# Attention with a null key: its value taken out of the values once per batch and added back as a constant row

### What does this kernel compute?

```python
def _L0_attn_ref(x, Wq, Wkv, null_kv, Wout):
    q = (x @ Wq).reshape(b, n, HEADS, DIM_HEAD).transpose(0, 2, 1, 3) * scale     # 16 heads of 64
    kv = x @ Wkv
    kv = jnp.concatenate([jnp.broadcast_to(null_kv, (b, 1, DIM_HEAD)), kv], axis=1)
    sim = jnp.einsum('bhid,bjd->bhij', q, kv)
    sim = jnp.where(causal_mask, mask_value, sim)
    attn = jax.nn.softmax(sim.astype(jnp.float32), axis=-1)
    out = jnp.einsum('bhij,bjd->bhid', attn, kv.astype(jnp.float32))
    return out.transpose(0, 2, 1, 3).reshape(b, n, HEADS * DIM_HEAD) @ Wout

x = x + 0.5 * _L0_ffn_ref(_layernorm(x), ...)
x = x + _L0_attn_ref(_layernorm(x), ...)
x = x + 0.5 * _L0_ffn_ref(_layernorm(x), ...)
```

### Which lines change?

With the null value subtracted from every value, the weighted sum of the others lacks exactly the null value once, since the probabilities of a row, that of the null key included, add up to one. So each head's output has the same vector added. `values_out` (a copy by ScalarE) becomes `values_in` (a subtraction by VectorE); `p0`, its transposes and its copies are gone; the last product of the output projection takes a tile of ones, filled once, where it took `p0_T`. One more load brings the null value onto all partitions at the start.

```diff
+        null_row = sb("null_row", [P, AD])
+        ones = sb("ones", [AH, P])
-        p0 = sb("p0", [P, B, NT, AH])
-        p0_T = sb("p0_T", [AH, T])
...
+            sp.dma_start(null_row[:, :], a_null.unsqueeze(0).broadcast_to([P, AD])).then_inc(aw_loaded, 16)
...
+            nc.gpsimd.memset(ones[:, :], 1.0)
...
-                    pool.wait_ge(aw_loaded, 16 * 5)
+                    pool.wait_ge(aw_loaded, 16 * 6)
...
-            def values_out(b):
-                act.wait_ge(av_done, b + 1)
-                nc.scalar.activation(av[:, b, :, :].rearrange("p t d -> p (t d)"), ps[:, PV_BANK, :], ACT.Copy).then_inc(av_ready, 1)
...
-            def p0_evac(b, h, bank):
-                act.wait_ge(p0T_done, 2 * b + h + 1)
-                if b and h == 0:
-                    act.wait_ge(ay_done, 2 * b)
-                nc.scalar.activation(p0_T[:, h * HALF:(h + 1) * HALF], ps[0:AH, bank, :], ACT.Copy).then_inc(p0T_ready, 1)
...
-                            if turn and t - 1 in P0_STEPS:
-                                p0_evac(b - 1, P0_STEPS.index(t - 1), PV_BANK)
...
-            def a_recip(pg, b, pl, t):
-
-                qh, hh, qt = STEPS[t]
+            def values_in(b):
+
+                dve.wait_ge(av_done, b + 1)
+                nc.vector.tensor_tensor(av[:, b, :, :], ps[:, PV_BANK, :].rearrange("p (t d) -> p t d", d=AD),
+                                        null_row[:, :].unsqueeze(1).broadcast_to([P, NT, AD]), ALU.subtract).then_inc(av_ready, 1)
+
+            def a_recip(pg, t):
+
                 dve.wait_ge(a_exp, NS * pg + t + 1)
                 nc.vector.reciprocal(a_rsum[:, t:t + 1], a_sum[:, t:t + 1]).then_inc(a_rsum_ready, 1)
-                dve.wait_ge(a_rsum_ready, NS * pg + t + 1)
-                nc.vector.tensor_tensor(p0[:, b, qt, bass.ds(2 * pl + hh, 1)], a_probs[:, t % RING, 0:1], a_rsum[:, t:t + 1],
-                                        ALU.mult).then_inc(p0_ready, 1)
...
+                    if (pair, t) == (0, 15):
+                        values_in(1)
...
                     for h in range(2):
                         keys_in(0, h)
+                    values_in(0)
                 finish(ph * B + 1, 1)
...
-            def p0_transposes(b, h, bank):
-
-                if h == 0:
-                    pe.wait_ge(p0_ready, NS * PAIRS * (b + 1))
-                for t in range(4):
-                    ins = nc.tensor.transpose(ps[0:AH, bank, t * P:(t + 1) * P], p0[:, b, 4 * h + t, :], ident[:, :])
-                ins.then_inc(p0T_done, 1)
...
-                    ins = nc.tensor.matmul(ps[:, bank, t * C:(t + 1) * C], p0_T[:, tok], null_out[:, :], start=False, stop=True)
+                    ins = nc.tensor.matmul(ps[:, bank, t * C:(t + 1) * C], ones[:, :], null_out[:, :], start=False, stop=True)
...
-                            if turn and t in P0_STEPS:
-                                h = P0_STEPS.index(t)
-                                if h == 0:
-                                    pe.wait_ge(pv_bank_free, 2 * pg + 2)
-                                else:
-                                    pe.wait_ge(p0T_ready, 2 * (b - 1) + 1)
-                                p0_transposes(b - 1, h, PV_BANK)
                             if turn and t in Y_STEPS:
                                 g = Y_STEPS.index(t)
                                 if g == 0:
-                                    pe.wait_ge(p0T_ready, 2 * b)
+                                    pe.wait_ge(pv_bank_free, 2 * pg + 2)
...
-                pe.wait_ge(a_exp, NS * (pg + 1))
-                for h in range(2):
-                    p0_transposes(B - 1, h, 2 + h)
                 gates(2 * B, B, 0)
-                pe.wait_ge(p0T_ready, 2 * B)
                 pe.wait_ge(pv_bank_free, 2 * (pg + 2))
                 outputs(B - 1, 0, 0)
```

More of the change, by code:

```diff
@@ L185, in build @@
         a_rsum_ready = sem("a_rsum_ready")
-        p0_ready = sem("p0_ready")
         a_normed = sem("a_normed")
@@ L191, in build @@
         apv_done = sem("apv_done")
-        p0T_done = sem("p0T_done")
-        p0T_ready = sem("p0T_ready")
         null_done = sem("null_done")
@@ L259, in build @@
         V1_TURN = (4, 5, 8, 9)
-        P0_STEPS = (12, 13)
         Y_STEPS = (13, 14)
@@ L699, in attention @@
                     query_0(0, 0, h)
-                values_out(0)
                 def second_batch(pair, t):
@@ L706, in second_batch, with body @@
                         norm_T_half(B + 1, 1, (t - 7) // 2, PV_BANK)
-                    if (pair, t) == (0, 15):
-                        values_out(1)
-                def body(b, pl, switch, first, last):
+                def body(b, pl, first, last):
                     for k in range(2):
                         pg = b * PAIRS + pl + k
-                        turn = switch and k == 0
                         for t in range(NS):
@@ L726, in attention @@
                 for b in range(B):
-                    body(b, 0, b > 0, b == 0, False)
+                    body(b, 0, b == 0, False)
                     for i in range(1, PAIRS // 2 - 1):
-                        body(b, i * 2, False, False, False)
-                    body(b, PAIRS - 2, False, False, b == B - 1)
+                        body(b, i * 2, False, False)
+                    body(b, PAIRS - 2, False, b == B - 1)
                 for t in range(NS - A_LAG, NS):
@@ L735, in attention @@
                 norm_T(2 * B, 0, 5)
-                for h in range(2):
-                    p0_evac(B - 1, h, 2 + h)
                 hidden(B)
@@ L1047, in body @@
                             if t >= 2:
-                                a_recip(pg, b, pl + k, t - 2)
+                                a_recip(pg, t - 2)
                             elif not (first and k == 0):
-                                a_recip(pg - 1, *before, NS + t - 2)
+                                a_recip(pg - 1, NS + t - 2)
                             if t - 1 == V0_STEPS[-1] and not (first and k == 0):
@@ L1065, in attention @@
                 for t in range(NS - 2, NS):
-                    a_recip(pg, B - 1, PAIRS - 1, t)
+                    a_recip(pg, t)
                 o_evac(pg, PAIRS - 1, 0)
```

### Where does the old version spend its time?

One profiled execution on the slowest core, in us unless ns is written; L12 is line 12 of the kernel. 1 busy time (PEld: TensorE's weight loads), 2 busy tenths in 40 slices (PEclk: granted clock), 3 DMA queues, 4 the chain that ended last, 5 costly groups with the idle time before them and its releaser, 6 DMA issues. The chain is left out here.

```text
span 1383.6 us, 29418 instructions
## 1 busy us (share of the span) xinstructions
PE 1263.4 (91%) x9584; PEld 524.8 (38%) x9584; DVE 1114.2 (81%) x1937; ACT 907.2 (66%) x1879; POOL 296.4 (21%) x520
## 2 busy tenths in 40 slices
PE   4599999999979999999989999999868999999996
PEld 2122222222245555554565555555642222222222
DVE  6899999999876777777734777776668999999997
ACT  3189999988845555555533555555325999998894
POOL 4300000002003333333312333333232000000100
PEclk9689999999979999999999999999977999999998
DMA  4611122452110000000000000000043212236322
GB/s 104 209 45 55 52 62 66 93 81 78 32 35 18 18 18 18 18 18 18 18 18 18 18 18 18 18 16 1 1 137 104 63 52 54 59 77 102 71 55 61
DMA packets 53797, 69.85 MB, mean 50 GB/s; under 512 B 21264, under 2 KB 31440, under 8 KB 53712
## 3 DMA queue, kind: packets, MB, share of 16 engines
q1 hardware_dynamic: 53712, 68.75, 20.2%
HBM read 37.79 MB, written 22.54 MB: 44 GB/s over the span
## 5 line engine op out<-in xcount | busy, mean ns | idle before, releaser
L920 DVE TENSOR_REDUCE neg_max<-ps 128x1 f32<-128x1024 f32 x512 | 591.6, 1217 | 26.0 <-PE ps L1194 24.0
L756 ACT ACTIVATE arena<-ps 128x512 f32<-128x512 f32 x1024 | 545.4, 597 | 86.2 <-PE ps L1209 74.0
L1209 PE MATMUL ps<-arena 50*128 50x512 bf16 x1024 | 324.2, 389 | 15.9 <-ACT arena L756 9.9
L992 DVE TENSOR_REDUCE a_neg_max<-ps 128x1 f32<-128x129 f32 (+7 forms) x256 | 193.5, 756 | 166.3 <-PE ps L1332 164.0
L1225 PE MATMUL ps<-arena 128*32 128x256 f32 (+1 forms) x3584 | 317.3, 426 | 8.5 <-ACT arena L756 3.1
L1194 PE MATMUL ps<-arena 48*128 48x512 bf16 x1024 | 299.3, 398 | 15.0 <-DVE neg_max L920 14.0
L591 POOL TENSOR_SCALAR arena<-arena,a_rsum 128x128 f32<-128x128 f32 (+7 forms) x256 | 192.1, 750 | 416.0 <-DVE a_rsum L998 415.6
L676 ACT ACTIVATE arena<-ps,a_neg_max 128x129 f32<-128x129 f32 (+7 forms) x256 | 189.7, 741 | 73.3 <-DVE a_neg_max L992 72.8
L684 ACT ACTIVATE arena<-ps 128x128 f32<-128x128 f32 (+1 forms) x192 | 87.2, 454 | 203.8 <-PE ps L1345 203.8
L1326 PE MATMUL ps<-arena 64*128 64x321 f32 (+7 forms) x512 | 194.7, 459 | 11.7 <-ACT arena L676 9.5
L1328 PE MATMUL ps<-arena 64*128 64x128 f32 (+6 forms) x512 | 198.0, 467 | 0.0
(11 more groups left out here) (117 smaller groups left out, 850.4 us busy)
## 6 DMA issues: line engine op xcount, KB each, us to landing
arena<-stack_dram SPq DMA_DIRECT2D x128, 192.0 KB, 3.3
stack_dram<-arena SPq DMA_DIRECT2D x48, 256.0 KB, 3.6
o_dram<-arena SPq DMA_DIRECT2D x32, 256.0 KB, 2.1
arena<-arena SPq DMA_DIRECT2D x32, 256.0 KB, 3.4
arena<-o_dram SPq DMA_DIRECT2D x30, 256.0 KB, 4.2
arena<-max_dram SPq DMA_DIRECT2D x256, 1.0 KB
x<-in_L_attn_x SPq DMA_DIRECT2D x2, 512.0 KB, 5.1
max_dram<-max_T SPq DMA_DIRECT2D x64, 8.0 KB, 1.6
```

The source lines that it names most:

```text
L756: nc.scalar.activation(probs[:, t, :], ps[:, EXP_BANK[t], :], ACT.Exp, scale=F_SCALE).then_inc(probs_ready, 1)
L920: nc.vector.tensor_reduce(neg_max[:, g, t:t + 1], ps[:, bank:bank + 2, :].rearrange("p a b -> p (a b)"), AX, ALU.max, negate=True).then_in ...
L992: nc.vector.tensor_reduce(a_neg_max[:, t:t + 1], a_region(t), AX, ALU.max, negate=True).then_inc(a_max, 1)
L1209: ins = nc.tensor.matmul(ps[:, bank, :], stack[rows, g, 1, kt * P:(kt + 1) * P], stack[rows, g, 0, h * HALF:(h + 1) * HALF], start=True, s ...
```

### What were the times without the change?

| what | us |
|---|---|
| time, median of 3 runs | 1378.17 (1377.01 to 1380.99) |
| span of the profiled execution | 1383.6 |
| TensorE matmuls busy in that span | 1263.4 (91%) |
| VectorE busy | 1114.2 (81%) |
| ScalarE busy | 907.2 (66%) |
| GpSimd busy | 296.4 (21%) |

### Did it help?

The kernel needs nearly the same time, 0.42% less.

| | before | after |
|---|---|---|
| time, median of 20 runs each, us | 1379.29 (1373.63 to 1386.03) | 1374.46 (1370.34 to 1376.47, without one run) |
| ratio to before, 95% interval | | 0.9958 [0.9946, 0.9971] |
| span of the profiled execution, us | 1383.6 | 1370.0 |
| VectorE busy, us | 1114.2 | 1076.4 |
| TensorE matmuls busy, us | 1263.4 | 1253.3 |

The ratio is 5.8 us of 1379.3 (4.0 to 7.5); the medians differ by 4.8 us. One of the 20 runs of the kernel after took 1665.3 us at a mean granted clock of 0.65 and is not in the ratio. The two profiled spans differ by 13.6 us, more than twice what the runs do. The profiled execution of the kernel before was one of its slowest: of 44 other executions of it, run beside the experiments, only two had a span longer than its 1383.6 us. So a difference of the spans has to be split before it is believed.

A forecast was written before the change was run, and what follows sets the result against it. TensorE was taken to set the pace in the attention. 3 + 2.1 + 0.3 + 1 = 6.4 us off 1378.17 us, with part of the steady term doubtful, gave 1372.5 us, 8 times in 10 between 1366.5 and 1377.5 us.

The forecast's parts named there:

- 3 us in the steady pairs of heads: Attention, 480 to 980 us: a fifth to a third of TensorE's 9.4 us wait and smaller waits comes back, 3 us.
- 2.1 us at the turn between the batches: Between batches, without the null key's transposes, the first output product starts at about 704.6 instead of 706.72 us: 2.1 us.
- 0.3 us at the end: After the last pair the transposes and copies lie beside the gating, so removing them was counted as only 0.3 us.
- 1 us in the mean for the clock: Behind the first output product: one chance in three that TensorE's clock drop goes, worth about 4 us, counted as 1 us.
- In the steady stretch only a small part of the removed work comes back: Attention, 480 to 980 us: of 36.2 us of removed products only what stood ahead of something TensorE waits for returns.
- What costs is the product, 162 ns a step: VectorE's small product at each attention step, 162 ns, 36.2 us from 480 to 980 us, is the work removed.
- The subtraction on VectorE costs nothing: A subtraction replaces ScalarE's copy, twice; the first falls into a 1.71 us idle stretch of VectorE and costs nothing.
- The fall of TensorE's clock behind the first output product may go with the wait: At the turn the clock falls to 0.64, then 0.50; one in three that this goes, worth about 4 us.

### Why was the prediction right, and where a step of it missed?

The kernel was forecast at 1372.5 us, 5.7 us off the 1378.17 us known then. The terms were 3 us in the steady pairs of heads, 2.1 us at the turn between the batches, 0.3 us at the end and 1 us in the mean for the clock, 6.4 us together, of which a little was taken off for doubt. Measured was 1374.46 us, a ratio of 0.9958 [0.9946, 0.9971] to the kernel before, 5.8 us off.

**The main cause is VectorE's wait for its own reciprocal, ahead of the product that is gone.** At each of 256 steps VectorE had to finish the reciprocal before it could start the product. With product and wait put back alone the time rose to a ratio of 0.9995 [0.9979, 1.0011]: nearly the whole gain went. From the first maximum of the attention to the last, that kernel took 563.14 us, and 558.76 us in a kernel with neither: 4.4 us. With only the wait put back, and no product, it took 563.24 us, and the ratio was 0.9983 [0.9968, 0.9998]. So in the profile the wait alone brings back all of the 4.4 us, and in the runs it brings back 3.4 us, where product and wait brought back 5.1 us, with intervals that overlap. The product without the wait was not run.

- *In the steady stretch only a small part of the removed work comes back.* Right: about 41 us of products left VectorE (256 of 162 ns), and 4.4 us came back, since TensorE sets the pace there (a steady pair went from 33.85 to 33.69 us).
- *That part is 3 us, a fifth to a third of the time that TensorE waits ahead of the transposes and behind the exponentials.* This is the term that was mis-sized: it measured 4.4 us. For the pairs behind the first one it was near, 2.8 us. It left out the first pair, where VectorE also normalizes the second batch and which the stretch that was read, 480 to 980 us, doesn't hold: 36.86 us with product and wait put back, and 35.16 to 35.30 us in four kernels without them. The clock doesn't explain it, as its mean over that pair was 0.84 in the first and 0.81 in the four.
- *What costs is the product, 162 ns a step.* This step failed for the steady pairs. The wait in front of it costs as much without the product: a steady pair took 33.92 us with the wait alone, 33.85 us with both and 33.69 us with neither. In the timeline VectorE starts a copy of 128 partitions 0.07 us after a reciprocal that is busy for 0.15 us when nothing is waited for, and 0.18 us after it when the wait stands between. The row of the product's group showed 7.7 us of idle time ahead of 223 products, which the forecast passed over; the overlap that the wait forbids is in no such row. In the first pair the product does count: that pair took 36.01 us with the wait alone and 36.86 us with both.
- *At the turn between the batches the output product starts 2.1 us earlier, without the transposes and without the wait for ScalarE's copies.* Right in the profile: with transposes, copies and waits put back the turn pair took 57.71 us against 55.54 us, 2.17 us, of which the transposes themselves are 0.44 us. In the total this term is not seen: that kernel's ratio, 0.9954 [0.9939, 0.9968], is that of the kernel after, over only six runs.
- *0.3 us at the end.* About 0.1 us: with transposes and copies back, the stretch from the last maximum of the attention to the first of the last ffn took 50.78 us against 50.66 us.
- *The subtraction on VectorE costs nothing.* Right for the first: it lies in an idle stretch of VectorE, 0.98 us in front of it and 0.04 us behind. The second wasn't measured by itself.
- *The fall of TensorE's clock behind the first output product may go with the wait, one in three, worth about 4 us.* The profile after has no fall there, and the turn pair fell from 62.81 to 55.54 us, which looks like a hit. It isn't shown to be one. With the old wait of 1.45 us back the clock stayed at full speed, and so it did with 1.5 us of idle time made in another way (turn 57.29 us). The kernel before had 1.45 us ahead of the first output product and 1.88 us ahead of the second, and no other kernel had both. 4.7 us of the 7.3 us are put down to this fall, in one execution of the kernel before.

The terms that the traces show are 4.4 for wait and product, 2.2 at the turn and 0.1 at the end, 6.7 us together; the measured 5.8 us (4.0 to 7.5) holds them. That the forecast came so near is in part luck: the 1 us for the clock, which no run bears out, stood in for most of the 1.4 us that the first term lacked.

The profiled spans differ by 13.6 us and the medians by 4.8 us because the profiled execution of the kernel before was one of its slowest and that of the kernel after one of its faster ones (1371.69 us against a median of 1374.46). The 4.7 us of the fall and 0.8 us of clock in the first pair are what the profiles show of this; the rest of it isn't placed.

The Trainium skill, "TensorE: Matmul & The Clock Gate", section "What's actually happening", says that the moment at which the clock changes varies from run to run of the same kernel. The profiles agree in the first pair: three kernels that run the same instructions there took 34.49 us (mean clock 0.87) and 35.30 and 35.29 us (0.81).

What stays open: TensorE's wait for VectorE ahead of the transposes, from 400 us to the end of the attention, fell only from 10.4 us in 33 waits to 8.5 us in 19, so no one row of waits holds the 4.4 us. Why the wait alone makes a steady pair 0.07 us longer than the wait with the product (33.92 against 33.85 us) isn't explained either; the idle time moves. From 480 to 980 us TensorE waited 8.6 us ahead of the transposes and 6.1 us, for ScalarE, ahead of the largest scores with the wait alone, 9.4 and 5.2 us with both, 7.4 and 5.2 us with neither. How often the clock falls at the turn can't be told from one profile of each kernel. Executions about 6 us above the median, at a mean clock of 0.959 or 0.960, came in the kernel before, but also with product and wait put back (1386.03 and 1385.42 us, of 12) and with the wait alone (1385.58 us, of 12), which have neither transposes nor a wait for copies at the turn; where in them the clock was low is not known.

### What carries over to other kernels?

Where a small instruction reads what the one before it wrote, the wait between them can cost as much as the instruction: look in the timeline at how far apart the starts are, not at the busy time. Here the wait alone, with no product behind it, made a steady pair of heads 0.23 us longer. When a stage has a first round that does extra work, read that round by itself before a term is sized from the steady rounds. And split a difference of two profiled spans into stretches with the granted clock beside them: 4.7 of 13.6 us here are put down to one fall of the clock, which no experiment brought back.

### What did the runs show of the hardware that was not expected?

- A copy of 128 partitions on VectorE starts 0.07 us behind a reciprocal of 128x1 that is busy for 0.15 us, when it doesn't wait for it. A wait on the reciprocal's semaphore makes it 0.18 to 0.19 us. A copy of 64 partitions starts 0.18 to 0.19 us behind the reciprocal with or without the wait.
- TensorE idle for 1.45 us (transposes, copies and waits put back) or 1.50 us (a wait alone) ahead of about 10 us of output products, and for 1.67 us ahead of the next ones, kept its granted clock at 1.00. In one execution of the kernel before, with 1.45 and 1.88 us in the same places, it fell to 0.50 behind the second idle stretch.
